# Mixture of eight experts with two towers: the last expert written out of the loop, with its layer 2 ahead of layer 3 of the last two experts

### Which function is being tuned?

```python
# x: (512, 1024); eW1: (8, 1024, 1024); eW2: (8, 1024, 512); eW3: (8, 512, 256)
# gW: (2, 1024, 8); tW1: (2, 256, 512); tW2: (2, 512, 256); tW3: (2, 256, 1); all float32
h = relu(einsum('bi,eio->beo', x, eW1) + eb1)
h = relu(einsum('beh,eho->beo', h, eW2) + eb2)
expert_out = einsum('beh,eho->beo', h, eW3) + eb3
gates = softmax(einsum('bi,tie->bte', x, gW) + gb, axis=-1)
tin = einsum('bte,bed->btd', gates, expert_out)
th = relu(einsum('btd,tdh->bth', tin, tW1) + tb1)
th = relu(einsum('bth,tho->bto', th, tW2) + tb2)
out = sigmoid(einsum('bth,tho->bto', th, tW3) + tb3)[..., 0]
```

### What does the change do?

The loop ends one expert earlier. Expert 7 is written out on each engine: its four pairs, then its layer 2 at once, with the last product of pair 3 behind the first two weight tiles of that layer; then layer 3 of experts 6 and 7 by turns, one output tile of each at a time, into four banks. The hidden layer 2 of expert 7 is kept in the room of `t_both`, so that the one of expert 6 stays. The weighing of expert 6's outputs moves from the loop to the tail, where VectorE does its additions too, and not GpSimd. The towers' first layer goes by contraction tile, both towers for one tile and then both for the other, and VectorE makes the second output tile ready in the order of the tasks. Weights of layer 3 and the towers have other slots and loads. What is computed is the same.

```diff
+LAST = E - 1
+LAST_ORDER = SPLIT_ORDER[:SPLIT_ORDER.index(("W3",))] + [("W2", i) for i in range(PAIRS)] \
+    + [("W3", 0), ("W3", 1), ("T1", 0), ("T1", 1), ("T2", 0), ("T2", 1)]
+LAST_OUT = [(0, 0), (1, 0), (0, 1), (1, 1)]
+GATE_ORDER = [(0, 0, 0), (0, 0, 1), (1, 0, 0), (1, 0, 1), (0, 1, 0), (1, 1, 0), (0, 1, 1), (1, 1, 1)]
+ADD_ORDER = GATE_ORDER
+LAST_W3_SLOT = 0
+TOWER_SLOT = {("T1", 0): 2, ("T1", 1): 4, ("T2", 0): 6, ("T2", 1): 8}
...
+BANK_LAST_OUT3 = [[0, 1], [7, 4]]
+BANK_TOWER1 = [[2, 3, 5, 6], [0, 7, 1, 4]]
...
+def used2(n):
+    return USED0 + (LAST - 1) * USED + NP + n + (1 if n > 1 else 0)
...
+        last_h2_hi, last_h2_lo = t_hi, t_lo
...
+            for n, what in enumerate([("G3", 2), ("G4", 2), ("G3", 3), ("G4", 3)]):
+                sp.wait_ge(slot_ready, split(e, *what))
+                load_w2(e, n)
+            for i in range(2):
+                u = LAST_UNIT["W3", i]
+                sp.wait_ge(slot_ready, split(e, "W2", i))
+                sp.dma_start(unit(u).rearrange("p (k m) -> p k m", k=K3), w3_load_dram(e - 1 + i)).then_inc(landed[u], DMA)
+            for before, what, src in [(("W2", 2), ("T1", 0), tW1[0]), (("W2", 3), ("T1", 1), tW1[1]),
+                                      (("W3", 0), ("T2", 0), tW2[0]), (("W3", 1), ("T2", 1), tW2[1])]:
+                u, src = LAST_UNIT[what], src.rearrange("(k p) m -> p k m", p=P)
+                sp.wait_ge(slot_ready, split(e, *before))
                 sp.dma_start(unit(u).rearrange("p (k m) -> p k m", k=src.shape[1]), src).then_inc(landed[u], DMA)
...
             def layer2(e):
-                first = isinstance(e, int)
+                first, last = isinstance(e, int) and e == 0, isinstance(e, int) and e == LAST
                 for n, m in by_tile(range(0, 6), MG) + by_bank(range(6, 8), MG):
                     k = ORDER2[n]
+                    if (first or last) and (n, m) == (2, 0):
+                        last_product(e, PAIRS - 1)
                     if first and (n, m) == (2, 0):
-                        last_product(e, PAIRS - 1)
                         turn_gates()
...
+                    if (first or last) and (n, m) == (0, 3):
+                        pe.wait_ge(upper_summed, 2 * nth(e, 3) + 1)
...
+            def last_layer3(which, o):
+                pe.wait_ge(slot_ready, split(LAST, "W3", which))
+                if which == 0:
+                    pe.wait_ge(h2_ready, K3 * LAST)
+                    pe.wait_ge(upper_done, nth(LAST, 3) + 1)
+                else:
+                    pe.wait_ge(h2_staged, K3 * E)
+                hi, lo = (h2_hi, h2_lo) if which == 0 else (last_h2_hi, last_h2_lo)
+                for k in range(K3):
+                    if which == 1 and o == 0:
+                        pe.wait_ge(h2_ready, K3 * LAST + k + 1)
+                    slot = (8 if which == 0 else LAST_W3_SLOT) + k // 2
+                    cols = slice((k % 2) * DO + o * P, (k % 2) * DO + (o + 1) * P)
+                    mm = triple(pe, banks[BANK_LAST_OUT3[which][o]][:], w_hi[:, slot, cols], w_lo[:, slot, cols],
+                                hi[:, k, :], lo[:, k, :], k == 0, k == K3 - 1)
+                mm.then_inc(out3_done, 1)
...
             layer2(0)
-            with nc.Fori(1, E, engines=(PE,), hint_back_edge=True) as e:
+            with nc.Fori(1, LAST, engines=(PE,), hint_back_edge=True) as e:
                 for i in range(PAIRS):
                     pair(e, i)
-                layer3(e, last=False)
+                layer3(e)
                 last_product(e, PAIRS - 1)
                 layer2(e)
-            layer3(E, last=True)
-            ready = splits(E) + 1
-            for t in range(T):
-                pe.wait_ge(slot_ready, ready + t + 1)
-                for i, (k, m) in enumerate((by_tile if t == 0 else by_bank)(range(KT1), KT2)):
-                    if i in ((0, KT2) if t == 0 else (0, 1)):
-                        pe.wait_ge(tin_ready[t], k + 1)
+            for i in range(PAIRS):
+                pair(LAST, i)
+            layer2(LAST)
+            for which, o in LAST_OUT:
+                last_layer3(which, o)
+            for k, t in by_tile(range(KT1), T):
+                pe.wait_ge(slot_ready, split(LAST, "T1", t))
+                pe.wait_ge(tin_ready, T * k + t + 1)
+                for m in range(KT2):
                     bank = BANK_TOWER1[t][m]
-                    if k == 0 and bank in BANK_HIDDEN2:
+                    if k == 0 and t == 0 and m == 0:
                         pe.wait_ge(h2_staged, K3 * E)
-                    if k == 0 and bank in BANK_OUT3:
-                        pe.wait_ge(tail_gated, GATED)
-                    slot, cols = 2 * t + k, slice(m * P, (m + 1) * P)
+                    if k == 0 and t == 1:
+                        which, o = next(at for at in LAST_OUT if BANK_LAST_OUT3[at[0]][at[1]] == bank)
+                        pe.wait_ge(tail_gated, GATE_ORDER.index((which, o, 1)) + 1)
+                    slot, cols = TOWER_SLOT["T1", t] + k, slice(m * P, (m + 1) * P)
                     mm = triple(pe, banks[bank][:], w_hi[:, slot, cols], w_lo[:, slot, cols],
                                 x_hi[:, t * OUT3 + k, :], x_lo[:, t * OUT3 + k, :], k == 0, k == KT1 - 1)
                     if k == KT1 - 1:
                         mm.then_inc(tower1_done, 1)
...
+                elif (layer, t) == ("T2", 0):
                     act.wait_ge(l2_done, K3 * E)
-                act.activation(wide(slice(2 * i, 2 * i + 2)), unit(u), ACT.Copy).then_inc(slot_hi, 1)
-            tower_hi(0)
-            tower_hi(1)
-            for m in range(K3 - 1):
+                else:
+                    act.wait_ge(slot_used, used2(at + 1))
+                act.activation(wide(slice(at, at + 2)), unit(u), ACT.Copy).then_inc(slot_hi, 1)
+            last_w3_hi(0)
+            last_w3_hi(1)
+            tower_hi("T1", 0)
+            tower_hi("T1", 1)
+            for m in range(K3):
                 take_hidden2(E, m)
-            tower_hi(2)
-            take_hidden2(E, K3 - 1)
-            tower_hi(3)
+            tower_hi("T2", 0)
             act.wait_ge(ones_ready, 1)
             act.activation(squash_sink[:], ones[:], ACT.Sigmoid).then_inc(squash_warm, 1)
-            for i, n in enumerate(TAIL_ADDS):
-                act.wait_ge(tail_added, i + 1)
+            for i, (o, t) in enumerate(by_output()):
+                n = t * OUT3 + o
+                if i == T:
+                    tower_hi("T2", 1)
+                act.wait_ge(tail_added, ADD_ORDER.index((1, o, t)) + 1)
                 act.activation(x_hi[:, n, :], task_in[:, n, :], ACT.Copy).then_inc(tin_hi_ready, 1)
...
+            g4_lo(e, 3)
+            c12_sum(e, 2)
+            upper_fold(e, 2)
+            lower_fold(e, 2)
+            c11_sum(e, 3)
+            w2_lo(e, 0)
+            c21_fold(e, 2)
+            c22_sum(e, 3)
+            c12_sum(e, 3)
+            pair_h1_lo(e, 2)
+            w2_lo(e, 1)
+            upper_fold(e, 3)
+            lower_fold(e, 3)
+            w2_lo(e, 2)
+            c21_fold(e, 3)
+            w2_lo(e, 3)
+            pair_h1_lo(e, 3)
...
+            last_w3_lo(0)
+            last_w3_lo(1)
+            tower_lo("T1", 0)
+            tower_lo("T1", 1)
+            for m in range(K3):
                 hidden2_lo(E, m)
-            tower_lo(2)
-            hidden2_lo(E, K3 - 1)
-            tower_lo(3)
-            dve.wait_ge(added, GATED * (E - 1) + 2)
+            tower_lo("T2", 0)
+            dve.wait_ge(added, GATED * (E - 1) - 2)
             dve.wait_ge(gates_landed, E * DMA)
-            gated_at, added_at = [], []
-            def tail_gate(n):
-                t, o = divmod(n, OUT3)
-                dve.wait_ge(out3_done, (E - 1) * OUT3 + o + 1)
-                dve.scalar_tensor_tensor(tail_out[:, n, :], banks[BANK_OUT3[o]][:], prm_of("b3", (E - 1) * OUT3 + o),
-                                         gates[:, t, :], ALU.add, ALU.mult).then_inc(tail_gated, 1)
-                gated_at.append(n)
-            def tail_add(n):
-                dve.wait_ge(tail_gated, gated_at.index(n) + 1)
-                dve.tensor_tensor(task_in[:, n, :], task_in[:, n, :], tail_out[:, n, :],
+            def tail_gate(which, o, t):
+                to, weight = (tail_before, gates) if which == 0 else (tail_out, last_gates)
+                dve.wait_ge(out3_done, OUT3 * (LAST - 1) + LAST_OUT.index((which, o)) + 1)
+                dve.scalar_tensor_tensor(to[:, t * OUT3 + o, :], banks[BANK_LAST_OUT3[which][o]][:],
+                                         prm_of("b3", (LAST - 1 + which) * OUT3 + o), weight[:, t, :],
+                                         ALU.add, ALU.mult).then_inc(tail_gated, 1)
+            def tail_add(which, o, t):
+                n = t * OUT3 + o
+                dve.wait_ge(tail_gated, GATE_ORDER.index((which, o, t)) + 1)
+                if which == 1:
+                    dve.wait_ge(tail_added, ADD_ORDER.index((0, o, t)) + 1)
```

(244 more changed lines are left out.)

48 lines of the change are left out of this document (25 added, 23 removed).

### What does the profiler show before the change?

One profiled execution on the slowest core, in us unless ns is written; L12 is line 12 of the kernel. 1 busy time (PEld: TensorE's weight loads), 2 busy tenths in 40 slices (PEclk: granted clock), 3 DMA queues, 4 the chain that ended last, 5 costly groups with the idle time before them and its releaser, 6 DMA issues.

```text
span 570.9 us, 8541 instructions
## 1 busy us (share of the span) xinstructions
PE 565.4 (99%) x2883; PEld 477.2 (84%) x2883; DVE 455.0 (80%) x576; ACT 310.8 (54%) x422; POOL 99.9 (18%) x106
## 2 busy tenths in 40 slices
PE   8999999999999999999999999999999999999998
PEld 6788888888888888888888888888888888888776
DVE  7998579975997769976899759977699768998493
ACT  3484566535763275724665356632757246654553
POOL 0201311052102411033200521024110332003000
DMA  9818675467726674467644577266644676426100
GB/s 324 227 51 233 155 224 130 156 164 173 170 82 190 174 179 110 147 166 201 175 121 162 149 183 167 89 198 175 173 100 147 165 210 168 118 73 211 47 1 0
DMA packets 39774, 86.87 MB, mean 152 GB/s; under 512 B 3521, under 2 KB 8769, under 8 KB 39762
## 3 DMA queue, kind: packets, MB, share of 16 engines
q1 hardware_dynamic: 29762, 66.50, 35.3%
q0 software_dynamic: 9856, 19.96, 20.1%
q10 hardware_dynamic: 144, 0.26, 0.2%
HBM read 86.68 MB, written 0.04 MB: 152 GB/s over the span
## 4 chain that ended last, share of the span: by engine, by line
PE 91%; DVE 3%; DMA 3%; ACT 1%; issue 1%; ACTq 0%; DVEq 0%
PE psum L493 33%; PE psum L496 17%; PE psum L348 14%; PE psum L349 14%; PE psum L350 14%; DMA w_raw<-eW_pairs 2%; DVE w_lo L1004 1%; DMA scratch<-xT 1%; DVE x_both L1135 0%; DVE t_both L1155 0%; DVE x_both L1133 0%; DVE scratch L1039 0%; ACT w_hi L959 0%; DVE scratch L1149 0%; ACT scratch L994 0%
## 5 line engine op out<-in xcount | busy, mean ns | idle before, releaser
L1004 DVE TENSOR_TENSOR w_lo<-w_raw,w_hi 128x1024 fp32r<-128x1024 f32 (+2 forms) x108 | 138.3, 1282 | 21.1 <-ACT w_hi L788 12.0
L348 PE MATMUL psum<-h_hi,w_hi 128*128 128x512 f32 (+1 forms) x340 | 131.9, 388 | 0.8 <-DVE h_lo L1020 0.8
L349 PE MATMUL psum<-h_lo,w_hi 128*128 128x512 f32 (+1 forms) x340 | 131.7, 387 | 0.0
L350 PE MATMUL psum<-h_hi,w_lo 128*128 128x512 f32 (+1 forms) x340 | 131.6, 387 | 0.0
L493 PE MATMUL psum<-t_both,w_hi 128*128 128x512 f32 x480 | 130.9, 394 | 0.0
L493 PE MATMUL psum<-x_both,w_hi 128*128 128x512 f32 x360 | 98.2, 394 | 0.0
L493 PEld LDWEIGHTS psum<-t_both,w_hi 128*128 128x128 f32 x480 | 82.6, 189 | 11.5
L1409 POOL DMA_DIRECT2D w_raw<-eW_pairs x30 | 25.9, 865 | 341.4 <-DMA w_raw<-eW_pairs 340.8
L1020 DVE SCALAR_TENSOR_TENSOR h_lo<-scratch,h_hi 128x512 fp32r<-128x512 f32 (+1 forms) x66 | 66.9, 1014 | 22.8 <-ACT scratch L851 19.5
L496 PEld LDWEIGHTS psum<-t_both,w_lo 128*128 128x128 f32 x480 | 73.7, 189 | 10.2
L1004 DVE TENSOR_TENSOR w_lo<-scratch,w_hi 128x512 fp32r<-128x512 f32 (+1 forms) x60 | 57.2, 954 | 24.6 <-ACT w_hi L781 24.0
(11 more groups left out here) (100 smaller groups left out, 582.4 us busy)
## 6 DMA issues: line engine op xcount, KB each, us to landing
w_raw<-eW_pairs SPq DMA_DIRECT2D x30, 768.0 KB, 4.2
w_raw<-eW SPq DMA_DIRECT2D x40, 512.0 KB, 4.0
scratch<-eW_pairs SPq DMA_DIRECT2D x30, 256.0 KB, 4.9
w_raw<-eW_pairs SPq DMA_DIRECT2D x30, 256.0 KB, 5.1
w_raw<-eW_pairs POOLq DMA_DIRECT2D x30, 256.0 KB, 5.0
scratch<-eW_pairs POOLq DMA_DIRECT2D x30, 256.0 KB, 6.5
scratch<-gates_dram POOLq DMA_DIRECT2D x8, 512.0 KB, 5.6
w_raw<-tW SPq DMA_DIRECT2D x4, 512.0 KB, 4.3
```

The lines of the kernel that those rows point to most:

```text
L348: pe.matmul(bank, weights_hi, moving_hi, start=first, stop=False)
L349: pe.matmul(bank, weights_hi, moving_lo, start=False, stop=False)
L350: return pe.matmul(bank, weights_lo, moving_hi, start=False, stop=last)
L1004: dve.tensor_tensor(wide(w_lo, slots), raw, wide(w_hi, slots).bitcast(F32), ALU.subtract).then_inc(slot_ready, 1)
```

### How long did it take before?

| | before |
|---|---|
| median of 3 runs | 572.77 us |
| the profiled execution | 572.65 us, span 570.9 us |
| granted TensorE clock | 1.00 |
| TensorE matmuls busy | 565.4 us (99%), 2883 instructions |
| VectorE busy | 455.0 us (80%), 576 instructions |
| ScalarE busy | 310.8 us (54%) |
| GpSimd busy | 99.9 us (18%) |
| DMA | 86.87 MB, mean 152 GB/s |
| chain that ended last | PE 91%, DVE 3%, DMA 3%, ACT 1%, issue 1% |

### What did the forecast say?

TensorE was taken to set the time, with 0.94 and 0.77 us of pauses and about 0.1 us of slower restarts to win. Likeliest was 572.8 less 1.8, so 571.0 us, range 570.2 to 572.3.

### Faster or slower?

Change in run time: -0.33%.

| | before | after |
|---|---|---|
| median | 572.89 us (9 runs) | 571.16 us (9 runs, 570.65 to 572.52) |
| ratio | | 0.9967, interval 0.9959 to 0.9976 |
| profiled execution | 572.65 us, span 570.9 us | 571.16 us, span 569.4 us |
| matmuls busy | 565.4 us, 2883 | 565.6 us, 2883 |
| VectorE busy | 455.0 us | 453.8 us |

What follows compares the result with a forecast made beforehand.

Steps and rivals of the forecast that it cites:

- the first pause: Inside layer 3 of expert 7, TensorE waits from 539.07 to 540.24 for the late last hidden tile: 0.94 us lost.
- The second pause: Between layer 3 and the first tower, TensorE waits while the first output tile is weighed, added and split: 0.77 us lost.
- The cover by the new order: Layer 3: expert 6's first tile, 2.7 us, covers hidden layer 2's conversion; two turns, 5.5 us, cover the 3.0 us chain.
- VectorE's end of that stage: In the tail, VectorE finishes the first tower layer near 559.3, about 2 us before TensorE needs that last tile.
- The low part of layer 2's first weights: At expert 7's layer 2, starting at 508.8, it takes layer 3's place, 505.05 to 506.27, in time by 2.5 us.
- the written-out code, fetched for the first time: It or VectorE's fuller tail stalls TensorE at three or four places, a microsecond each: 574.0 us; chance of slower 0.05.
- slower restarts: On TensorE, the restarts after both pauses run about 0.1 us longer in all.

### Why was the prediction right?

**What was said to bound the end.** TensorE was said to pause only twice near the end, 0.94 us inside layer 3 of expert 7 and 0.77 us between layer 3 and the first tower. Right: those two waits, for the last hidden tile and the first weighed tile, are missing from the trace after, and nothing stands in their place. Their absence is the main cause of the gain. With expert 7 written out and nothing moved, the pauses stayed (0.79 and 0.66 us idle by the trace) and the kernel took 572.88 us against 572.93; with the new order it took 571.16.

**Why the pauses were there.** The first was read as a late hidden tile that needs more matmuls as cover. The runs show a nearer cause: ScalarE and VectorE took a tower's weights through their queues ahead of that tile, of 1.06 and 1.23 us. With the loop and layer 3 of the kernel before, and only the two tower splits moved later, the pause fell from 0.94 to 0.21 us, and the kernel took 571.68 us. The changed kernel cures the first pause twice. It too has those splits behind the last hidden tile, and it has expert 6's tile as cover: its last hidden tile is ready at 534.53, some 2.6 us before TensorE wants it, so that by this estimate the new order would have covered the queue's delay of about 0.9 us as well. That the whole of the first pause went does not show that cover was missing.

The second pause is a chain of weighing, addition, high part and low part, 541.58 to 544.59, of 3.0 us against 12 matmuls or 2.7 us. That difference of 0.3 us is not the pause of 0.77. The rest lies ahead of the chain: VectorE begins to weigh 0.76 us after the start of the tile's last matmul (540.82), where one step is 0.23. In the kernel with the two splits later it begins 0.54 us after it (540.53 against 539.99), since no tower split is in the way, and the pause is 0.60 us. So about 0.2 us of the second pause was queue too, and for the remaining 0.60 us other matmuls are the cover: by turns, with 24 matmuls behind that tile, the pause is 0; with 12, in the changed kernel with layer 3 expert by expert, it was 0.45 us. The Trainium skill, "PSUM — Partial Sum Buffer", section "Engine vs sequencer instructions", says that the queues of ScalarE, VectorE and GpSimd are strictly first in, first out; the trace agrees for ScalarE and VectorE: the weight split of 537.25 on ScalarE ran ahead of the hidden tile at 538.20, and that of 538.34 on VectorE ahead of its low part at 539.49, though TensorE did not need those weights before the towers' second layer.

**The cover by the new order.** Expert 6's first tile was to cover the conversion of the last hidden tile, and two turns of layer 3, 5.5 us, the chain ahead of the towers. Right. After, the first tile is ready 1.9 us before TensorE wants it. With layer 3 expert by expert the kernel took 572.17 us, with pauses of 0.45 and 0.41 us; the stretch from the first float32 `triple` to the last matmuls was 1.18 us longer. The 0.41 us lie in a bank that VectorE emptied late, as its own order stayed that of the turns, so they are not the price of TensorE's order alone.

**The towers by contraction tile.** The prediction put VectorE's end of that stage near 559.3 with time to spare, and gave the towers' new order no term of its own. The end was nearly right (559.30 + 0.69 = 559.99, of which 0.53 us are the later start). But the order carries much, and the prediction says nothing of when the second output tiles are wanted. In the changed kernel the first of them is ready at 547.21, 1.5 us before TensorE comes to it; with the towers task by task TensorE comes to it 12 matmuls earlier, and the kernel took 572.56 us, with one pause of 1.42 us and the stretch to the last matmuls 1.63 us longer. VectorE's order was not turned with it there, and some 0.57 us of the pause lie in that. In these kernels the turns in layer 3 need the contraction order of the towers; without it most of the 2.02 us is lost again.

**The start of layer 2 and the written-out code.** The low part of layer 2's first weights was said to be in time by 2.5 us, and the written-out code, fetched for the first time, was named as a risk. The low part was in time by 2.4 us. The risk did not come true: with expert 7 written out and nothing moved, the stretch from the first float32 `triple` to the last matmuls is 558.88 us against 558.87.

**The sum.** The prediction took 0.94 + 0.77 us and 0.1 us for slower restarts, 1.8 us. The medians moved by 572.89 - 571.16 = 1.73 us. From the first float32 triple to the last matmuls the trace shows 2.02 us. The mis-sized term is the restart: behind the first pause the 14 steps from 540.24 to 543.59 take 3.35 us, against 14 x 0.227 = 3.18; behind the second the 12 steps from 544.59 to 547.40 take 2.81 against 2.72. That is 0.17 + 0.09 = 0.26 us, and not 0.1; 0.94 + 0.77 + 0.26 is 1.97 of the 2.02 us. The 0.3 us between trace and medians is within what the start of the kernel varies by, below, and the fastest of the nine runs moved by 2.02 us too. That the forecast of 1.8 lies so close to the 1.73 us of the medians is partly luck.

### What carries over to other kernels?

A short pause of a saturated TensorE at the end of a phase is worth asking two things: what stands in the queue ahead of the tile that it waits for, and how long the chain is against the matmuls that can run meanwhile. Moving work that nobody needs yet behind the tile cured 0.73 of 0.94 us by itself; the chain ahead of the towers, 0.60 of 0.77 us, needed other matmuls as cover. The time from the last matmul's start to the engine that reads its tile, 0.54 us here, belongs to the chain. When the order of one stage is turned, the next stage's order must follow the order in which the tiles now come, on TensorE and on VectorE.

### What did the runs show that was not expected?

The start of the kernel has no fixed length, with the same code. The first float32 triple starts at 7.84 us (before), 8.37 (after), 8.71 (expert 7 written out and nothing moved), 7.67 (changed, with layer 3 expert by expert), 7.71 (changed, with the towers task by task) and 7.76 (before, with the two tower splits later). The device time of the six profiled executions is this start, plus the body (the stretch from there to the last six matmuls), plus 5.94 to 5.97 us in every one, so up to 1.04 us of difference lies there. There is one trace of each kernel; that one kernel varies as much is seen in the nine runs of the changed kernel, 570.65 to 572.52 us, without a trace of each. Most of it comes from the moment at which TensorE's matmuls speed up: the first eight float32 matmuls take 2.11 to 3.01 us, while their start varies by 0.20 us only. The weight loads of its first matmuls, on zeros, before and then after:

```profile
3.73 0.15 PEld L638 LDWEIGHTS psum<-scratch 128*128 128x128 bf16 x1 [0.28 <-issue]
4.08 0.10 PEld L638 LDWEIGHTS psum<-scratch 128*128 128x128 bf16 x1 [0.20 <-issue]
```

```profile
3.73 0.15 PEld L701 LDWEIGHTS psum<-scratch 128*128 128x128 bf16 x1 [0.28 <-issue]
4.16 0.15 PEld L701 LDWEIGHTS psum<-scratch 128*128 128x128 bf16 x1 [0.27 <-issue]
```

A matmul of 512 columns takes 0.43 us of the engine while it is slow, and 0.23 us later: the lower of its two levels, 1.2 GHz, and then the upper, 2.4 GHz, with the engine busy since 1.19. The profile's granted clock reads 1.00 for both stretches in both kernels, so the steps show it and that column does not. Before, the ninth load comes 0.35 us after the eighth, so the rise fell there; after, all are still 0.43 apart, and the first eight float32 matmuls take 2.65 instead of 2.14 us. The Trainium skill, "TensorE: Matmul & The Clock Gate", section "What's actually happening", says that the moment of the rise differs from run to run of one kernel. The six starts agree.

A restart is slow too, without falling back to steps of 0.43 us: behind a pause the first step is 0.30 to 0.34 us and the next are 0.23 to 0.24 instead of 0.227 (540.24, 540.58, 540.82, 541.06), so the two pauses cost 0.17 and 0.09 us on top of the 0.94 and 0.77. The cause was not tested.
